# A recurrent block: bias moved into the tanh, x loaded in pieces, one filler per step, another order at the end, and warming products left out of steps that have a filler

## The chip, the cores and the metric

The kernel runs on one NeuronCore of a Trainium2 chip. The metric is the device time of one execution in microseconds (us); before the change three runs gave a median of 304.58 us. TensorE is called PE here (its weight loads have a row of their own, PEld), VectorE is DVE, ScalarE is ACT, GpSimd is POOL and SyncE is SP.

## The reference

A linear recurrence with a tanh, 512 steps long, over a batch of 8 and a width of 128, is followed by a residual, a layer norm, a gated feed-forward part and a second residual with layer norm:

```
u  = x @ Wi.T + bi ;  sp = x @ Ws.T + bs
for t in range(512):
    state = tanh(state @ A.T + u[t] @ B.T) + sp[t]
    y[t]  = state @ C.T
x1  = layernorm(x + y @ Wo.T + bo)
out = layernorm(x1 + (silu(x1 @ wg.T) * (x1 @ wu.T)) @ wd.T)     # int8-like weights times 1/127
```

Only the loop over t is serial. Everything in float32; the input is (8, 512, 128), the hidden width is 384.

## The kernel before, in words

**Folding.** The kernel keeps h = tanh(...) in place of the state. With state = h + sp, the argument of the next tanh is A h + (A Ws) x[t-1] + (B Wi) x[t] + constant. The products A Ws and B Wi are formed once at the start (`AWs_T`, `BWi_T`), and all that depends on x is computed ahead for 16 steps at a time.

**Blocks and steps.** The 512 steps are cut into 32 blocks ("periods") of 16 steps; a block holds 16 x 8 = 128 columns. `pre[parity]` is a PSUM bank that holds the ahead-computed part of a block. A step is `chain_step` on PE (A times the last h, 8 columns, added into `pre`), then `chain_tanh` on ACT, which writes 8 columns of `h`; PE's next `chain_step` waits for it (`h_ready`), ACT's next tanh waits for PE (`z_ready`).

**Fillers.** All other products are put on PE between two chain steps, by hand: behind the chain step of step i stands a list of "if i == ..." lines. Such a product of 128 columns is a filler here: `mix_h`, `mix_x`, `mix_bias` (the attention output and residual), `pre_x`, `pre_prev_x`, `pre_bias` (the next block's ahead part), `transpose_x1`, `gate`, `up`, `down`, `residual` (the feed-forward part of earlier blocks). `pre_bias` adds the constant of the tanh's argument, spread over 128 columns (`z_wide`), by a product with the identity.

**Warming products.** `keep_warm(n)` multiplies a bfloat16 tile that nobody reads, n columns wide; its result goes to a bank of its own. It stands in every step but the ninth of each period (WARM = 448 columns), in the first period with some extra ones.

**by_columns.** Every product is four instructions of 32 output rows each. In the trace a float32 product is 8 PE and 8 PEld instructions, a bfloat16 one 4 and 4.

**Program.** Periods 0 to 3 are straight code, periods 4 to 29 are a loop of two periods per turn (`Fori`), periods 30 and 31 and the end are straight code again. In the trace the straight stretch and the loop's first turn end with period 5.

**Loads.** SP issues `wc` (A, B, Wi, Ws and the two bias columns, 257 KB), `wo`, the row of bo, and then all of x but the first two blocks in one transfer of 1920 KB. ACT issues the first two blocks of x and the integer weights.

**Other engines.** DVE does the layer norms, the copy of the transposed x1, and the gate's products (`hidden`: `gt`, then `hid`). POOL does the inverse roots and copies x into `x_blk`. ACT does three gate tanhs per period behind chain tanhs 13 to 15. SP stores one block of output per period.

**The end.** After the last chain tanh, PE does `mix_h(1)` (the last block's attention output), a warming product, `residual`, three `down`, eight warming products (TAIL_WARM), and then `transpose_x1`, which waits for the last block's first layer norm; gates, ups, downs, the second norm and the store follow.

Of the kernel before, what the change touches and what calls it, by code (L numbers as in the profile page):

```python
# [33 lines left out]
X_CHUNKS = [(0, 2 * BLK), (2 * BLK, SEQ * BATCH)]  # L34
TAIL_WARM = 8
# [4 lines left out]
def post_ln_recurrent_block(nc, x_t, w_chain, w_out, bo_row, w_gate_up, w_down, out):  # L40
# [5 lines left out]
    with ctx:  # L46
# [25 lines left out]
        z_wide = sb("z_wide", [D, BLK])  # L72
        bs_wide, bi_wide = sb("bs_wide", [D, BLK]), sb("bi_wide", [D, BLK])
        out_rows = sb("out_rows", [BLK, D])
        warm = sb("warm", [128, 512], mybir.dt.bfloat16)
# [19 lines left out]
        warm_ps = bank("warm_ps")  # L95

# [6 lines left out]
        wc_loaded, wo_loaded, ffn_loaded = sem("wc_loaded"), sem("wo_loaded"), sem("ffn_loaded")  # L103
        x_loaded = [sem(f"x_loaded{i}") for i in range(len(X_CHUNKS))]
        warm_ready = sem("warm_ready")
# [27 lines left out]
        def _(sp):  # L133
            sp.dma_start(wc[:], w_chain[:, :]).then_inc(wc_loaded, 16)
            sp.dma_start(wo[:], w_out[:, :]).then_inc(wo_loaded, 16)
            sp.dma_start(bo_rows[:], bo_row[:, :].broadcast_to([BLK, D])).then_inc(wo_loaded, 16)
            a, b = X_CHUNKS[1]
            sp.dma_start(x_sb[:, a:b], x_t[:, a:b]).then_inc(x_loaded[1], 16)
# [5 lines left out]
            with nc.sync.Fori(0, NBLK // 2) as j:  # L144
                store(j * 2, 0)
                store(j * 2 + 1, 1)
            for parity in range(2):
                sp.wait_ge(y_stored[parity], 16 * (NBLK // 2))

        @block.gpsimd  # L150
        def _(pool):
# [21 lines left out]
            pool.wait_ge(x_loaded[0], 16)  # L173
            nc.gpsimd.tensor_copy(x_blk[:, 0, BATCH:BATCH + BLK], x_sb[:, 0:BLK]).then_inc(x_blk_ready, 1)
            copy_x(1, 1, first=True)
            pool.wait_ge(x_loaded[1], 16)
            pool.wait_ge(half_ready, 1)

            def period(k, parity):
# [7 lines left out]
            with nc.gpsimd.Fori(1, NBLK // 2 - 1) as j:  # L187
                period(j * 2, 0)
                period(j * 2 + 1, 1)
# [7 lines left out]
        def _(act):  # L197
            a, b = X_CHUNKS[0]
            act.dma_start(x_sb[:, a:b], x_t[:, a:b]).then_inc(x_loaded[0], 16)
# [3 lines left out]
            def chain_tanh(k, i, parity):  # L203
# [3 lines left out]
                                     TANH).then_inc(h_ready, 1)  # L207
# [6 lines left out]
            def period(k, parity, ffn=True):  # L214
                for i in range(STEPS):
                    chain_tanh(k, i, parity)
                    if ffn and 13 <= i < 13 + HT:
                        gate_tanh(k - 1, i - 13)

            period(0, 0, ffn=False)  # L220
# [5 lines left out]
            period(LAST, 1)  # L226
            for j in range(HT):
                gate_tanh(LAST, j, gate_ps=last_gate[j], tile=j)


        @block.tensor
        def _(pe):
# [21 lines left out]
            def pre_prev_x(k, parity):  # L254
                by_columns(pre[parity][:, 0:BLK], AWs_T, x_blk[:, parity, 0:BLK],
                           start=False, stop=False)

            def pre_bias(parity):
                by_columns(pre[parity][:, 0:BLK], ident[:], z_wide[:], start=False, stop=True)
# [48 lines left out]
            def period(k, parity, ffn_down=2, nxt=True):  # L308
# [31 lines left out]
            pe.wait_ge(warm_ready, 1)  # L340
# [3 lines left out]


            pe.wait_ge(wc_loaded, 16)
            by_columns(gate_ps[:, 0:D], Wi, B_T, start=True, stop=True).then_inc(products, 1)
            by_columns(up_ps[:, 0:D], Ws, A_T, start=True, stop=True).then_inc(products, 1)
            pe.wait_ge(wide_ready, 2)
            by_columns(pre[0][:, 0:BLK], B_T, bi_wide[:], start=True, stop=False)  # L350
            by_columns(pre[0][:, BATCH:BLK], A_T, bs_wide[:, 0:BLK - BATCH], start=False, stop=False)
            pe.wait_ge(folded, 1)
            pe.wait_ge(x_loaded[0], 16)
            by_columns(pre[0][:, 0:BLK], BWi_T, x_sb[:, 0:BLK], start=False, stop=False)
            pe.wait_ge(folded, 2)
            by_columns(pre[0][:, BATCH:BLK], AWs_T, x_sb[:, 0:BLK - BATCH], start=False, stop=True).then_inc(z_ready, 1)

            for i in range(1, STEPS):
                chain_step(0, i, 0)
                keep_warm(WARM // 2 if i in (11, 15) else WARM)  # L360
                if i in (6, 7, 10, 12, 13, 14):
                    keep_warm(192)
# [4 lines left out]
                if i == 3:  # L367
                    pe.wait_ge(consts_ready, 2)
                    by_columns(mix_ps[:, 0:BLK], A_T, bs_wide[:], start=True, stop=False)
# [232 lines left out]
```

## Time and profile before

| what | value |
|---|---|
| time, median of 3 runs | 304.58 us (303.89 to 305.21) |
| the profiled execution's own time | 304.31 us |
| its span in the trace | 302.3 us |
| PE busy | 97% of the span |
| DVE, ACT busy | 36% each |
| POOL busy | 15% |
| mean granted TensorE clock | 0.994 of full |

The span runs from the first to the last thing in the trace; 2.0 us of the execution's time lie around it. The busy share of PE counts modelled ends of pipelined products, so it does not say that PE is the limit. The granted clock is a share of full speed: 1.00 is 2.4 GHz, 0.50 is 1.2 GHz.

### The profile page before, as it was taken

The page shows a single profiled execution, that of the slowest core. Times are in us where ns is not written, and L with a number is a line of the kernel's source. Part 1 is how long each engine was busy: PE and PEld are TensorE (multiplying, and loading weights), DVE is VectorE, ACT ScalarE, POOL GpSimd, SP SyncE. Part 2 cuts the span into 40 slices and gives each one's busy share as a digit, 9 for nine tenths or more (in the row PEclk, how much of TensorE's full clock was granted, in tenths as well). Part 3 has the DMA queues.
Part 4 walks back from the last instruction along what each step waited for, and adds up shares of the span by engine and source line. Part 5 has one row for each costly group of instructions (what it writes and reads, how often), then busy time and mean ns, then how long its engine had stood idle before and what let it go on. Part 6 is the DMA issues. An engine that isn't in the chain of part 4 may idle for free.

```text
span 302.3 us, 23840 instructions
## 1 busy us (share of the span) xinstructions
PE 292.4 (97%) x10536; PEld 189.9 (63%) x10536; DVE 109.3 (36%) x367; ACT 108.3 (36%) x609; POOL 43.9 (15%) x103
## 2 busy tenths in 40 slices
PE   7799998999999999999999999999999999999994
PEld 4456665666666666666666666666666666666563
DVE  1123323333324333433343343324333433343343
ACT  1233332333333333333333333333333333333320
POOL 1011111011111101111110111111101111110120
PEclk9889999999999999999999999999999999999999
DMA  6500000000000000000000000000000000000000
GB/s 195 226 2 7 14 12 6 13 11 9 9 9 0 9 9 9 9 9 9 9 0 9 9 9 9 9 9 0 9 9 9 9 9 9 9 0 13 13 13 17
DMA packets 5639, 5.61 MB, mean 19 GB/s; under 512 B 624, under 2 KB 5232, under 8 KB 5488
## 3 DMA queue, kind: packets, MB, share of 16 engines
q1 hardware_dynamic: 5184, 4.53, 4.7%
q10 hardware_dynamic: 432, 0.72, 0.7%
q8 instruction: 21, 0.34, 0.5%
q14 instruction: 2, 0.02, 0.0%
HBM read 3.15 MB, written 2.10 MB: 17 GB/s over the span
## 4 chain that ended last, share of the span: by engine, by line
PE 94%; issue 3%; DMA 1%; DVE 1%; ACT 0%; POOLq 0%; POOL 0%; DVEq 0%
PE warm_ps L238 33%; PE pre_even L238 14%; PE pre_odd L238 14%; PE down_ps L238 9%; PE gate_ps L238 7%; PE mix_ps L238 7%; PE up_ps L238 7%; PE x1T_ps L238 2%; DMA wc<-w_chain 1%; ACT h L205 0%; POOLq L46 0%; DVE gt L472 0%; DVE hid L476 0%; POOL rs L163 0%; DVE y L445 0%
## 5 line engine op out<-in xcount | busy, mean ns | idle before, releaser
L238 PE MATMUL warm_ps<-warm 128*32 128x448 bf16 (+3 forms) x2032 | 186.4, 353 | 1.4 <-DVE warm L501 1.2
L205 ACT ACTIVATE h<-pre_even 128x8 f32<-128x8 f32 x256 | 45.3, 177 | 94.3 <-PE pre_even L238 94.3
L205 ACT ACTIVATE h<-pre_odd 128x8 f32<-128x8 f32 x256 | 45.3, 177 | 87.1 <-PE pre_odd L238 87.1
L163 POOL TENSOR_TENSOR rs<-rs,minus_half 128x1 f32<-128x1 f32 x64 | 35.1, 548 | 234.6 <-DVE rs L441 234.6
L238 PE MATMUL pre_even<-h,wc 128*32 128x8 f32 x2040 | 64.4, 187 | 1.3 <-issue 1.0
L238 PEld LDWEIGHTS pre_even<-h,wc 128*32 128x32 f32 x2040 | 41.3, 108 | 38.0 <-ACT h L205 5.8
L238 PE MATMUL pre_odd<-h,wc 128*32 128x8 f32 x2048 | 64.2, 186 | 0.3
L238 PEld LDWEIGHTS pre_odd<-h,wc 128*32 128x32 f32 x2048 | 40.9, 108 | 36.4 <-ACT h L205 2.8
L238 PEld LDWEIGHTS warm_ps<-warm 128*32 128x32 bf16 x2032 | 60.9, 100 | 3.5 <-issue 1.4
L472 DVE SCALAR_TENSOR_TENSOR gt<-th,gate_ps 128x384 f32<-128x384 f32 x31 | 17.2, 554 | 61.9 <-ACT th L211 61.9
L238 PE MATMUL down_ps<-wd,hid 128*32 128x128 f32 x768 | 38.1, 271 | 0.5 <-DVE hid L476 0.5
L238 PE MATMUL gate_ps<-x_T,wgu 128*32 128x128 f32 x752 | 38.0, 271 | 0.0
L238 PE MATMUL up_ps<-x_T,wgu 128*32 128x128 f32 x752 | 37.7, 271 | 0.0
L465 DVE COPY x_T<-x1T_ps 128x128 f32<-128x128 f32 x32 | 9.3, 292 | 60.7 <-PE x1T_ps L238 60.7
L238 PEld LDWEIGHTS gate_ps<-x_T,wgu 128*32 128x32 f32 x752 | 24.2, 108 | 5.6
L238 PEld LDWEIGHTS down_ps<-wd,hid 128*32 128x32 f32 x768 | 24.4, 108 | 5.4 <-DVE hid L476 0.8
L238 PEld LDWEIGHTS up_ps<-x_T,wgu 128*32 128x32 f32 x752 | 24.2, 108 | 5.6
L211 ACT ACTIVATE th<-gate_ps 128x128 f32<-128x128 f32 x94 | 25.6, 272 | 0.0
L445 DVE TENSOR_SCALAR x<-mix_ps,mv,rs 128x128 f32<-128x128 f32 x32 | 13.1, 409 | 20.6 <-POOL rs L163 20.6
L445 DVE TENSOR_SCALAR y<-down_ps,mv,rs 128x128 f32<-128x128 f32 x32 | 13.1, 409 | 20.6 <-POOL rs L163 20.6
L476 DVE TENSOR_TENSOR hid<-gt,up_ps 128x384 f32<-128x384 f32 x31 | 17.2, 554 | 1.1
L437 DVE BATCH_NORM_AGGREGATE mv<-stats 128x2 f32<-128x6 f32 x64 | 11.7, 182 | 6.0
(78 smaller groups left out, 222.5 us busy)
## 6 DMA issues: line engine op xcount, KB each, us to landing
out<-y SPq DMA_DIRECT2D x32, 64.0 KB, 1.5
x_sb<-x_t SPq DMA_DIRECT2D x1, 1920.0 KB, 11.1
wgu_int<-w_gate_up ACTq DMA_DIRECT2D x1, 384.0 KB, 4.6
wc<-w_chain SPq DMA_DIRECT2D x1, 257.0 KB, 3.7
wd_int<-w_down ACTq DMA_DIRECT2D x1, 192.0 KB, 6.4
x_sb<-x_t ACTq DMA_DIRECT2D x1, 128.0 KB, 3.9
wo<-w_out SPq DMA_DIRECT2D x1, 128.0 KB, 3.9
bo_rows<-bo_row SPq DMA_DIRECT2D x1, 64.0 KB, 6.2
```

The lines of the kernel that those rows point to most:

```text
L163: nc.gpsimd.tensor_tensor(rs[:, n, 1:2], rs[:, n, 0:1], minus_half[:], ALU.pow).then_inc(root_ready, 1)
L205: nc.scalar.activation(h[:, parity, i * BATCH:(i + 1) * BATCH], pre[parity][:, i * BATCH:(i + 1) * BATCH], TANH).then_inc(h_ready, 1)
L211: nc.scalar.activation(th[:, j, :], gate_ps[:, j * BLK:(j + 1) * BLK], TANH, scale=0.5).then_inc(th_ready, 1)
L238: last = mm(out[c:c + WIDE], weights[:, c:c + WIDE], moving, start=start, stop=stop, skip_group_check=True)
L437: return signal(nc.vector.bn_aggr(mv[:, n, :], stats[:, n, :]))
L445: nc.vector.tensor_scalar(dst, v, mv[:, n, 0:1], rs[:, n, 1:2], ALU.subtract, ALU.mult).then_inc(done, 1)
L465: nc.vector.tensor_copy(x1_T[:], x1T_ps[:, 0:BLK]).then_inc(x1T_copied, 1)
L472: gated = signal(nc.vector.scalar_tensor_tensor(out=gt[:], in0=th[:], scalar=1.0, in1=tiles(gate_ps), op0=ALU.add, op1=ALU.mult))
L476: nc.vector.tensor_tensor(hid[:], gt[:], tiles(up_ps), ALU.mult).then_inc(hid_ready, 1)
```

## The change

1. **Bias.** The tanh's constant is no longer added on PE. `pre_bias`, `z_wide` and `bi_wide` go; two columns, `first_bias` and `step_bias`, are computed at the start, and every chain tanh gets one as its bias operand. In the kernel before, the bias of the instruction is the constant 0.0 inside the instruction; now it is a column of 128 values in memory.
2. **Start.** `wc` comes in three parts with semaphores of their own; the first tanh is computed from a product of 8 columns in a bank of its own (`first_ps`); the warming tile is a ready constant, so that PE no longer waits for DVE's memset.
3. **x in pieces.** Four blocks are loaded at the start (256 KB), and after each even store two more blocks (128 KB), 13 times, in a loop on SP. POOL waits for them (`x_streamed`).
4. **One filler per step.** The 16 remaining fillers of a period are laid out anew, one behind each chain step. The gate tanhs stand one step earlier (12 to 14), in the last period two (11 to 13).
5. **Warming products.** In periods 2 to 30 only the last step keeps one. Period 1 has them in four steps that have no filler and in the last. In period 0 each step keeps one of 448 columns, the extra ones go. The last period has one, in a step without a filler.
6. **End.** `residual(30)` moves into the last step of the last period; the warming product behind `mix_h(1)` goes; TAIL_WARM is 4; the last store is split in two halves, one issued by SP and one by ACT.

How the order of instructions moves. PE, in the loop's second period, steps 8 and 9 (`pre_odd` is the chain step), before:

```order
L238 MATMUL pre_odd<-h,wc 32x8 x4
L238 MATMUL x1T_ps<-ident,x 32x128 x4
L238 MATMUL mix_ps<-out_rows,ident 32x128 x4
L246 REGISTER_ALU
L238 MATMUL pre_odd<-h,wc 32x8 x4
L238 MATMUL warm_ps<-warm 32x448 x4
L238 MATMUL mix_ps<-mix_x_T,x_blk 32x128 x4
```

and of the change, steps 7 to 9 of the same period:

```order
L262 MATMUL pre_odd<-h,wc 32x8 x4
L262 MATMUL x1T_ps<-ident,x 32x128 x4
L270 REGISTER_ALU
L262 MATMUL pre_odd<-h,wc 32x8 x4
L262 MATMUL mix_ps<-out_rows,ident 32x128 x4
L270 REGISTER_ALU
L262 MATMUL pre_odd<-h,wc 32x8 x4
L262 MATMUL gate_ps<-x_T,wgu 32x128 x4
```

The transposition and `mix_bias` have a step each, `mix_x` has gone to the last step, and no warming product stands between a chain step and its filler.

ACT at the start of the program, with what each instruction waits for (`h` is the chain's tanh), before:

```order
L199 DMA x_sb<-x_t 128x256
L200 DMA wgu_int<-w_gate_up 128x768
L201 DMA wd_int<-w_down 128x384
L205 ACT_TABLE_LOAD
L205 ACTIVATE h<-pre_even 128x8 [waits z_ready] x16
```

and of the change:

```order
L215 DMA x_sb<-x_t 128x256
L216 DMA wc<-w_chain 128x128
L217 DMA wgu_int<-w_gate_up 128x768
L218 DMA wd_int<-w_down 128x384
L239 ACT_TABLE_LOAD [waits z_ready]
L239 ACTIVATE h<-x1T_ps,bias 128x8 [waits folded]
L222 ACTIVATE h<-pre_even,bias 128x8 [waits z_ready,folded]
```

The tanhs have a second input, `bias`. The load of the function table now stands behind the wait for the first product (`z_ready`), because the first tanh has two waits and the load stands right ahead of it; before it waited for nothing.

PE from the last step to the last block's transposition, before:

```order
L238 MATMUL pre_odd<-h,wc 32x8 x4
L238 MATMUL warm_ps<-warm 32x448 x4
L238 MATMUL up_ps<-x_T,wgu 32x128 x4
L238 MATMUL mix_ps<-WoC_T,h 32x128 x4
L238 MATMUL warm_ps<-warm 32x512 x4
L238 MATMUL down_ps<-ident,x_T 32x128 x4
L238 MATMUL down_ps<-wd,hid 32x128 x12
L238 MATMUL warm_ps<-warm 32x512 x32
L238 MATMUL x1T_ps<-ident,x 32x128 x4
```

and of the change:

```order
L262 MATMUL pre_odd<-h,wc 32x8 x4
L262 MATMUL down_ps<-ident,x_T 32x128 x4
L262 MATMUL mix_ps<-WoC_T,h 32x128 x4
L262 MATMUL down_ps<-wd,hid 32x128 x12
L262 MATMUL warm_ps<-const-bfloat16-1.0 32x512 x16
L262 MATMUL x1T_ps<-ident,x 32x128 x4
```

The residual (`down_ps<-ident,x_T`) stands ahead of `mix_h` now, and half of the warming products ahead of the transposition are gone.

The core of the diff:

```
@@ sync engine
-            sp.dma_start(wc[:], w_chain[:, :]).then_inc(wc_loaded, 16)
+            sp.dma_start(wc[:, D:3 * D], w_chain[:, D:3 * D]).then_inc(bw_loaded, 16)
+            sp.dma_start(wc[:, 3 * D:4 * D + 2], w_chain[:, 3 * D:4 * D + 2]).then_inc(ws_loaded, 16)
...
-            a, b = X_CHUNKS[1]
-            sp.dma_start(x_sb[:, a:b], x_t[:, a:b]).then_inc(x_loaded[1], 16)
+            sp.dma_start(x_sb[:, 2 * BLK:AHEAD * BLK], x_t[:, 2 * BLK:AHEAD * BLK]).then_inc(x_streamed, 16)
...
+            def load_pair(j):
+                sp.wait_ge(x_streamed, (j + 1) * 16)
+                at = bass.ds((j * 2 + AHEAD) * BLK, 2 * BLK)
+                sp.dma_start(x_sb[:, at], x_t[:, at]).then_inc(x_streamed, 16)
+            with nc.sync.Fori(0, (NBLK - AHEAD) // 2) as j:
+                store(j * 2, 0)
+                load_pair(j)
+                store(j * 2 + 1, 1)
...
@@ scalar engine
-                                     TANH).then_inc(h_ready, 1)
+                                     TANH, bias=step_bias).then_inc(h_ready, 1)
...
+            act.wait_ge(folded, 2)
+            act.wait_ge(z_ready, 1)
+            nc.scalar.activation(h[:, 0, 0:BATCH], first_ps[:, 0:BATCH], TANH,
+                                 bias=first_bias).then_inc(h_ready, 1)
...
@@ tensor engine
                 for i in range(STEPS):
                     chain_step(k, i, parity)
-                    if i != 8:
+                    if i == STEPS - 1 or not ffn_down and 1 <= i < 5:
                         keep_warm(WARM)
-                    if not ffn_down and 4 <= i < 8:
-                        keep_warm(192)
                     if i == 0:
                         mix_h(1 - parity)
-                    if i == 1 and nxt:
+                    if i == 1 and ffn_down:
+                        residual(k - 2, first=(ffn_down == 1))
+                    if 2 <= i < 2 + HT and ffn_down:
+                        down(k - 2, i - 2)
+                    if i == 5:
                         pre_x(k + 1, 1 - parity)
-                    if i == 2 and nxt:
+                    if i == 6:
                         pre_prev_x(k + 1, 1 - parity)
-                    if i == 3 and nxt:
-                        pre_bias(1 - parity)
-                    if i == 4 and ffn_down:
-                        residual(k - 2, first=(ffn_down == 1))
-                    if 5 <= i < 5 + HT and ffn_down:
-                        down(k - 2, i - 5)
+                    if i == 7:
+                        transpose_x1(k - 1, 1 - parity)
                     if i == 8:
-                        transpose_x1(k - 1, 1 - parity)
                         mix_bias()
-                    if i == 9:
+                    if 9 <= i < 9 + HT:
+                        gate(k - 1, i - 9)
+                    if 12 <= i < 12 + HT:
+                        up(i - 12)
+                    if i == STEPS - 1:
                         mix_x(k, parity)
-                    if 10 <= i < 10 + HT:
-                        gate(k - 1, i - 10)
-                    if 13 <= i < 13 + HT:
-                        up(i - 13)
...
             mix_h(1)
-            keep_warm(512)
-            residual(LAST - 1)
             for j in range(HT):
                 down(LAST - 1, j)
```

## Rows read from the trace of the kernel before

**Rows 1.** Timeline of one step in the loop: start us, us, engine, line, operation.

```profile
152.60 0.25 PE L238 MATMUL pre_even<-h,wc 128*32 128x8 f32 x8
152.69 0.37 PE L238 MATMUL warm_ps<-warm 128*32 128x448 bf16 x4
152.88 0.40 PE L238 MATMUL pre_odd<-x_blk,prev_x_T 128*32 128x128 f32 x8
152.92 0.18 ACT L205 ACTIVATE h<-pre_even 128x8 f32<-128x8 f32 x1 [0.37 <-PE pre_even L238]
```

**Rows 2.** Timeline, a step of the last period without a filler, and the next.

```profile
282.89 0.25 PE L238 MATMUL pre_odd<-h,wc 128*32 128x8 f32 x8
...
283.44 0.16 PEld L238 LDWEIGHTS pre_odd<-h,wc 128*32 128x32 f32 x8 [0.37 <-ACT h L205]
```

**Rows 3.** Timeline of ACT: first chain tanh of periods 2, 6 and 10.

```profile
27.32 0.18 ACT L205 ACTIVATE h<-pre_even 128x8 f32<-128x8 f32 x1 [0.20 <-PE pre_even L238]
...
64.55 0.18 ACT L205 ACTIVATE h<-pre_even 128x8 f32<-128x8 f32 x1 [0.24 <-PE pre_even L238]
...
99.46 0.18 ACT L205 ACTIVATE h<-pre_even 128x8 f32<-128x8 f32 x1 [0.22 <-PE pre_even L238]
```

**Rows 4.** The page's instruction queue, and windows 46.93:50.78 (busy us, instructions by engine).

```profile
q8 instruction: 21, 0.34, 0.5%
...
46.93:50.78 3.85, 3.43 (x124) 2.29 (x125) 0.90 (x3) 1.06 (x6) 0.46 (x1) 1.00 0.02 4
```

**Rows 5.** Chain, DMA, windows (clock, DMA share, GB/s last) and ACT, 8 to 19 us.

```profile
11.78 1.75 issue
...
x_sb<-x_t SPq DMA_DIRECT2D x1, 1920.0 KB, 11.1
...
14.00:15.00 1.00, 1.00 (x28) 0.84 (x21) 0.13 (x1) 0.21 (x2) 0.00 (x0) 0.50 0.09 16
...
11.43 0.18 ACT L205 ACTIVATE h<-pre_even 128x8 f32<-128x8 f32 x1 [0.37 <-PE pre_even L238]
...
14.97 0.18 ACT L205 ACTIVATE h<-pre_even 128x8 f32<-128x8 f32 x1 [0.73 <-PE pre_even L238]
...
15.56 0.18 ACT L205 ACTIVATE h<-pre_even 128x8 f32<-128x8 f32 x1 [0.41 <-PE pre_even L238]
...
18.60 0.18 ACT L205 ACTIVATE h<-pre_odd 128x8 f32<-128x8 f32 x1 [0.47 <-PE pre_odd L238]
```

**Rows 6.** Windows, near the end of the span: PE busy first, granted clock third last.

```profile
299.00:300.00 1.00, 0.00 (x0) 0.00 (x0) 0.27 (x2) 0.00 (x0) 0.55 (x1) 1.00 0.00 0
```

**Rows 7.** Timeline of the start.

```profile
2.21 1.28 ACT L205 ACT_TABLE_LOAD   x1 [2.21 <-issue]
...
5.24 0.29 DVE L508 COPY prev_x_T<-gate_ps 128x128 f32<-128x128 f32 x1
...
7.07 0.18 ACT L205 ACTIVATE h<-pre_even 128x8 f32<-128x8 f32 x1 [3.58 <-PE pre_even L238]
```

**Rows 8.** Groups of instructions by line: busy us, mean ns of one.

```profile
L205 ACT ACTIVATE h<-pre_even 128x8 f32<-128x8 f32 x256 | 45.3, 177 | 94.3 <-PE pre_even L238 94.3
...
L465 DVE COPY x_T<-x1T_ps 128x128 f32<-128x128 f32 x32 | 9.3, 292 | 60.7 <-PE x1T_ps L238 60.7
...
L445 DVE TENSOR_SCALAR y<-down_ps,mv,rs 128x128 f32<-128x128 f32 x32 | 13.1, 409 | 20.6 <-POOL rs L163 20.6
```

**Rows 9.** Timeline of the end, from the last `mix_h` to the last transposition.

```profile
291.06 0.42 PE L238 MATMUL mix_ps<-WoC_T,h 128*32 128x128 f32 x8
...
291.80 0.55 DVE L476 TENSOR_TENSOR hid<-gt,up_ps 128x384 f32<-128x384 f32 x1
...
292.27 0.29 DVE L431 BATCH_NORM_STATS2 stats<-mix_ps 128x6 f32<-128x128 f32 x1
...
293.77 0.38 DVE L445 TENSOR_SCALAR x<-mix_ps,mv,rs 128x128 f32<-128x128 f32 x1
...
294.81 0.40 PE L238 MATMUL x1T_ps<-ident,x 128*32 128x128 f32 x8
```

More of the change, by code:

```diff
@@ L142, in store @@
                 sp.dma_start(out[bass.ds(k * BLK, BLK), :], y[:, parity, :]).then_inc(y_stored[parity], 16)
-            with nc.sync.Fori(0, NBLK // 2) as j:
+            def load_pair(j):
[6 more added lines that the diff above has]
+                store(j * 2 + 1, 1)
+            with nc.sync.Fori((NBLK - AHEAD) // 2, NBLK // 2 - 1) as j:
                 store(j * 2, 0)
                 store(j * 2 + 1, 1)
-            for parity in range(2):
-                sp.wait_ge(y_stored[parity], 16 * (NBLK // 2))
+            store(LAST - 1, 0)
+            sp.wait_ge(y_ready, LAST + 1)
+            sp.dma_start(out[LAST * BLK:LAST * BLK + BLK // 2, :], y[0:BLK // 2, 1, :]).then_inc(y_stored[1], 16)
+            sp.wait_ge(y_stored[0], 16 * (NBLK // 2))
+            sp.wait_ge(y_stored[1], 16 * (NBLK // 2 + 1))
         @block.gpsimd
@@ L188, in _ @@
                 period(j * 2, 0)
-                period(j * 2 + 1, 1)
+                period(j * 2 + 1, 1, loads=j)
             period(LAST - 1, 0)
@@ L212, in gate_tanh, with period @@
                                      scale=0.5).then_inc(th_ready, 1)
-            def period(k, parity, ffn=True):
-                for i in range(STEPS):
+            def period(k, parity, gates_at=12, first=0):
+                for i in range(first, STEPS):
                     chain_tanh(k, i, parity)
-                    if ffn and 13 <= i < 13 + HT:
-                        gate_tanh(k - 1, i - 13)
-            period(0, 0, ffn=False)
+                    if gates_at and gates_at <= i < gates_at + HT:
+                        gate_tanh(k - 1, i - gates_at)
+            act.wait_ge(folded, 2)
+            act.wait_ge(z_ready, 1)
+            nc.scalar.activation(h[:, 0, 0:BATCH], first_ps[:, 0:BATCH], TANH,
+                                 bias=first_bias).then_inc(h_ready, 1)
+            act.wait_ge(folded, 4)
+            period(0, 0, gates_at=None, first=1)
             period(1, 1)
@@ L336, in period, with last_period @@
-                    if 13 <= i < 13 + HT:
-                        up(i - 13)
-            pe.wait_ge(warm_ready, 1)
+                    if 9 <= i < 9 + HT:
[3 more added lines that the diff above has]
+                    if i == STEPS - 1:
+                        mix_x(k, parity)
+            def last_period():
+                for i in range(STEPS):
+                    chain_step(LAST, i, 1)
+                    if i == 5:
+                        keep_warm(WARM)
+                    if i == 0:
+                        mix_h(0)
+                    if i == 1:
+                        residual(LAST - 2)
+                    if 2 <= i < 2 + HT:
+                        down(LAST - 2, i - 2)
+                    if i == 6:
+                        transpose_x1(LAST - 1, 0)
+                    if i == 7:
+                        mix_bias()
+                    if 8 <= i < 8 + HT:
+                        gate(LAST - 1, i - 8)
+                    if 11 <= i < 11 + HT:
+                        up(i - 11)
+                    if i == 14:
+                        mix_x(LAST, 1)
+                    if i == 15:
+                        residual(LAST - 1)
@@ L350, in _ @@
[L350 to L351 removed]
             pe.wait_ge(folded, 1)
[L353 to L356, printed above, removed]
+            pe.wait_ge(x_loaded, 16)
@@ new lines, in _ @@
+            by_columns(first_ps[:, 0:BATCH], BWi_T, x_sb[:, 0:BATCH], start=True, stop=True).then_inc(z_ready, 1)
+            by_columns(mix_ps[:, 0:1], B_T, bi_col, start=True, stop=False)
+            by_columns(mix_ps[:, 0:1], A_T, bs_col, start=False, stop=True).then_inc(products, 1)
+            by_columns(pre[0][:, BATCH:BLK], BWi_T, x_sb[:, BATCH:BLK], start=True, stop=False)
+            pe.wait_ge(folded, 3)
+            by_columns(pre[0][:, BATCH:BLK], AWs_T, x_sb[:, 0:BLK - BATCH], start=False, stop=True)
```

94 lines of the change are left out of this document (46 added, 48 removed).

## The prediction

> **What bounds the kernel now.** The page of the profile has PE busy nearly all of the span, which looks like a kernel limited by PE. So I read the timeline of a single step first, and it says otherwise. In a step with a warming product and a filler the chain product starts at 152.60, the warming product at 152.69, the filler at 152.88, and the tanh at 152.92 [rows 1]. So the tanh comes 0.32 us after its chain product, takes 0.18, and 0.045 later the next chain product starts. A step without a filler lasts just as long, 283.44 - 282.89 = 0.55, and there PE's weight loads stood idle for 0.37 [rows 2]. In the loop 64 steps take 99.46 - 64.55 = 34.91 us, 0.545 a step [rows 3]. The step is therefore bounded by the round trip PE, ACT, PE. The warming product and the filler lie in the time in which PE would wait for the tanh. 511 such steps are 279 us, so what can be won lies in steps that last longer than 0.545, ahead of the first and behind the last.
>
> I looked for longer steps in ACT's timeline. There are two places. From period 2 to period 6, 64 steps take 64.55 - 27.32 = 37.23 us, 2.32 more than in the loop [rows 3]. And 8 steps from 11.43 to 18.60 take 7.17 us where 8 x 0.545 = 4.36 would do, 2.81 more [rows 5].
>
> **Waits for code, periods 2 to 5.** Between two of the long steps, 46.93 to 50.78, PE ran 124 products and 125 weight loads, about 250 instructions [rows 4]. The queue that brings instructions moved 0.34 MB in 21 packets, 16 KB each [rows 4]. That fits 256 instructions of 64 bytes to a packet. So PE waits about once per 16 KB of straight code, and one such round takes 3.85 us. A step with a warming product has 8 + 8 instructions for the chain, 4 + 4 for the warming product and 8 + 8 for the filler, 40 in all: 256 last 6.4 steps, or 3.49 us, less than the 3.85 that a refill takes. Without the warming product a step has 32: 256 last 8 steps, or 4.36 us, more than 3.85. The waits should go, with half a microsecond to spare. Bounds are 0 and 2.32; I take 2.3, since the margin exceeds the wait. The loop's later turns have no such waits.
>
> Here a page and a row differ. The Trainium skill, "Runtime: NRT & Kernel Launch", section "Instruction fetch mechanics", says that code comes in blocks of 16 KiB, 256 instructions, fetched while the last one runs, and that crossing a block's end is mostly hidden. The size agrees with the trace; that it is hidden does not, since it costs 2.32 us here. By the page this term would be 0.
>
> **The stall at 11.8 us.** PE issued nothing for 1.75 us [rows 5]. The 1920 KB of x needed 11.1 us from issue to landing [rows 5], so they were still on their way when the stall began, and PE went on at 13.5. I read this as code queued behind x. After it the granted clock is 0.50, 1.2 GHz [rows 5], and steps last longer. With 256 KB at the start instead of 1920 the block of code should come in time. Bounds 0 and 2.81; I take 2.8, as nothing else that large was on its way. The later pieces (128 KB each) are issued behind a store, three periods ahead of their use, so POOL's new wait and what is queued behind it, the inverse roots, see them long landed; on SP the odd store stands behind a wait that was met a pair of periods before. Cost 0; without that cover, a late landing would delay a norm, which has about 1 us to spare ahead of the transposition.
>
> **The end.** Call the last `mix_h` T, 291.06. Now the norm of the last block starts at T + 1.21, since DVE is busy with `hid` until 291.80 + 0.55, T + 1.29, and the transposition follows at T + 3.75 [rows 9]. The gate tanhs come two steps earlier in the last period, so `hid` ends at T + 1.29 - 1.09 = T + 0.2, and the norm can start when `mix_h` is done, about T + 0.5. From the norm's start to the normalized block is 293.77 + 0.38 - 292.27 = 1.88 us [rows 9], which gives T + 2.4. The `down` products end by T + 0.9 and four warming products by about T + 1.8, where eight held the transposition back. So it starts near T + 2.4, 1.35 earlier; at least 0.5 (the earlier `hid` alone), at most 1.4. The rest of the end is unchanged. The store in two halves I put at 0.
>
> **The start.** The loads are smaller, so the first product can start up to 0.5 us earlier, and the first tanh needs one product less. But its table load, 1.28 us and long over at 3.5 now [rows 7], moves behind the wait for that product. From DVE's copy of the folded weights, 5.24 to 5.53 [rows 7], a product and its way to ACT (0.06 + 0.33), then 1.28 and 0.05 of handing over make 7.25, against 7.07 now [rows 7]; with loads 0.4 earlier, 6.85. Around that PE stands idle, and the clock could reach its higher level later. I take 0, bounds 0.5 either way.
>
> **The tanh's bias column.** No row of ACT shows an instruction with such an operand. From below it costs nothing: ACT waits 0.37 us ahead of each tanh and the column never changes [rows 1]. From above I take DVE: a normalization with two such columns takes 409 ns, a copy of the same tile 292 [rows 8], so 58 ns for one, and 511 x 0.058 = 29.9 us. I take 0, since the nearest row is ACT's own tanh of 177 ns [rows 8]; DVE's is another engine and operation.
>
> The Trainium skill, "ScalarE: Activation LUTs", section "What ACT_TABLE_LOAD costs", speaks against this: a tanh with a column for its bias takes about 93 ns longer than one with the number in the instruction. An estimate by that page is 0.638 us a step and some 345 us in all. The 177 ns here is near its figure for the plain form; the other form no run here shows.
>
> **Other edits.** Fillers moved between steps cost nothing while each ends before the tanh does, and one of 0.22 us without a warming product ends sooner than now. The closest order is `hid`: as at the end now it ends 1.29 us behind the start of the next period [rows 9], with gate tanhs a step earlier 0.74, and the first `down` stands at 2 x 0.545 = 1.09, so 0.35 us are left.
>
> **Sum.** The profiled execution took 304.31 us (span 302.3), 0.27 under the median of 304.58. 304.31 - 2.3 - 2.8 - 1.35 - 0 - 0 = 297.9.
>
> **The rivals.**
>
> *The bias column lies on the round trip.* Then each step grows by it: with 58 ns 297.9 + 29.9 = 327.8. It decides from (304.58 - 297.9) / 511 = 13 ns a step on. For it: DVE's rows, where such operands lengthen the instruction. Against: ACT idles ahead of every tanh.
>
> *The clock falls.* Without warming products PE computes for about 0.3 us of each 0.545. A step at 1.2 GHz took 15.56 - 14.97 = 0.59 [rows 5], 0.045 more. If the clock is low for half of some 480 steps, that is 10.8 us and 308.7; for all, 319.5. It decides from 150 steps on. For it: the clock fell after a stall of 1.75 us. Against: from 299 to 300 us PE did nothing and the clock stayed at 1.00 [rows 6], and the changed steps always hold a product. The Trainium skill, "TensorE: Matmul & The Clock Gate", section "A second HAM failure mode: psum-queue depth-cycling", tells of frequent short pauses between products that made the clock swing between its two levels, which is this mechanism.
>
> *The waits for code stay,* because a refill follows the queue and not the count: 297.9 + 2.3 = 300.2. For it: no row shows what starts a refill. Against: waits that come back every 250 instructions. The page named above would have it so.
>
> *The stall stays,* so x was not its cause: 297.9 + 2.8 = 300.7. For it: the loads at the start still come to 1.4 MB by their sizes. Against: that is 1.7 MB less than now.
>
> **How the numbers follow.** I give the forecast 0.43, the bias column 0.25, the clock 0.10, the waits for code 0.08, the stall 0.07, and smaller shifts 0.07. The forecast's own range is 296 to 300 from the bounds of start and end. The two rivals that leave a gain reach to 301, the clock to 309 and beyond, a bias column of up to 30 ns, about a quarter of that case, to 313. So 295.6 to 314 leaves out about 2 in 10. A measurement tells this kernel from no change at about 0.5%, 1.5 us. Faster: 0.43 + 0.08 + 0.07 + 0.03 = 0.61. Slower: 0.25 + 0.08 + 0.02 = 0.35. Same: 0.04.
>
> **What would show it.** The chain tanh's mean duration and the spacing of tanhs in the loop (177 ns and 0.545) decide the bias column; the granted clock by stretch decides the warming products; 64 steps from period 2 to 6 at 34.9 us would show the waits for code gone, and 8 steps around 11 us at 4.4 the stall; the transposition near T + 2.4 the end; the table load's place and the first tanh the start. I am wrong above all if a step gets longer than 0.545.

## The result: 13% slower, by a longer tanh in every step

The changed kernel takes 344.17 us (343.73 to 344.69, 4 runs), the kernel before 304.47 on the same chip (303.89 to 305.21, 4 runs). The ratio is 1.130 (95% interval 1.127 to 1.134). I had forecast 297.9, with 314 as the range's upper end. The profiled execution took 343.73, its span is 342.0, which is 39.7 more than before.

The page of the changed kernel (busy time, share and instructions by engine; the chain that ended last by engine; the queue that brings instructions):

```profile
PE 267.8 (78%) x8508; PEld 125.3 (37%) x8508; DVE 108.8 (32%) x366; ACT 154.2 (45%) x609; POOL 45.2 (13%) x103
...
q8 instruction: 18, 0.29, 0.3%
...
PE 49%; ACT 38%; issue 11%; DVE 0%; POOL 0%; POOLq 0%; DVEq 0%; ACTq 0%
```

PE has 2,000 products less and is no longer busy all the time. ACT has as many instructions as before and 46 us more work, and it now appears in the chain. The groups of instructions on ACT (busy us, mean ns of one) say which instruction that is:

```profile
L222 ACT ACTIVATE h<-pre_odd,bias 128x8 f32<-128x8 f32 x256 | 68.4, 267 | 86.6 <-PE pre_odd L262 86.6
L222 ACT ACTIVATE h<-pre_even,bias 128x8 f32<-128x8 f32 x255 | 68.1, 267 | 86.7 <-PE pre_even L262 86.7
L228 ACT ACTIVATE th<-gate_ps 128x128 f32<-128x128 f32 x94 | 25.2, 268 | 0.0
```

A chain tanh takes 267 ns where it took 177 [rows 8], 90 more, though it reads the same eight columns. The gate tanhs have no column of bias and kept their duration. Next, one step in the loop (timeline: start us, us, engine, line, operation), to hold against [rows 1]:

```profile
150.45 0.25 PE L262 MATMUL pre_even<-h,wc 128*32 128x8 f32 x8
...
150.53 0.41 PE L262 MATMUL down_ps<-wd,hid 128*32 128x128 f32 x8
...
150.77 0.27 ACT L222 ACTIVATE h<-pre_even,bias 128x8 f32<-128x8 f32 x1 [0.37 <-PE pre_even L262]
151.08 0.16 PEld L262 LDWEIGHTS pre_even<-h,wc 128*32 128x32 f32 x8 [0.42 <-ACT h L222]
```

From product to tanh it is 0.32 us as before, and from the tanh's end to the next chain product again some 0.04. Only the tanh itself grew. ACT's wait ahead of it is 0.37 as before: no part of the column's cost is hidden in that wait.

ACT's timeline, the first chain tanhs of periods 2, 6 and 10 [rows 3], then steps 8 and 16 and the window that held the low clock [rows 5] (granted clock third last):

```profile
26.72 0.27 ACT L222 ACTIVATE h<-pre_even,bias 128x8 f32<-128x8 f32 x1 [0.37 <-PE pre_even L262]
...
67.43 0.27 ACT L222 ACTIVATE h<-pre_even,bias 128x8 f32<-128x8 f32 x1 [0.37 <-PE pre_even L262]
...
108.14 0.27 ACT L222 ACTIVATE h<-pre_even,bias 128x8 f32<-128x8 f32 x1 [0.37 <-PE pre_even L262]
...
11.37 0.27 ACT L222 ACTIVATE h<-pre_even,bias 128x8 f32<-128x8 f32 x1 [0.37 <-PE pre_even L262]
...
16.54 0.27 ACT L222 ACTIVATE h<-pre_odd,bias 128x8 f32<-128x8 f32 x1 [0.45 <-PE pre_odd L262]
...
14.00:15.00 1.00, 0.82 (x36) 0.30 (x24) 0.00 (x0) 0.45 (x2) 0.00 (x0) 1.00 0.00 0
```

64 steps take 40.71 us in the straight code (periods 2 to 5) and 40.71 in the loop, 0.636 a step: the waits for code are gone. Steps 8 to 16 take 5.17, which is 8 x 0.636 and 0.08: the stall is gone too, and the granted clock there is 1.00 (2.4 GHz), as in every window that I read.

The start, with [rows 7], and the end, from the last `mix_h`, with [rows 9]:

```profile
4.93 1.28 ACT L239 ACT_TABLE_LOAD   x1 [4.93 <-PE x1T_ps L262]
6.22 0.27 ACT L239 ACTIVATE h<-x1T_ps,bias 128x8 f32<-128x8 f32 x1
...
6.54 0.25 PE L262 MATMUL pre_even<-h,wc 128*32 128x8 f32 x8 [1.17 <-ACT h L239]
...
331.75 0.42 PE L262 MATMUL mix_ps<-WoC_T,h 128*32 128x128 f32 x8
332.24 0.30 DVE L463 BATCH_NORM_STATS2 stats<-mix_ps 128x6 f32<-128x128 f32 x1 [0.48 <-PE mix_ps L262]
...
333.61 0.41 DVE L477 TENSOR_SCALAR x<-mix_ps,mv,rs 128x128 f32<-128x128 f32 x1 [0.20 <-POOL rs L178]
...
334.07 0.43 PE L262 MATMUL x1T_ps<-ident,x 128*32 128x128 f32 x8 [0.37 <-DVE x L477]
...
339.03 0.41 DVE L477 TENSOR_SCALAR y<-down_ps,mv,rs 128x128 f32<-128x128 f32 x1 [0.73 <-POOL rs L178]
339.46 0.53 SPq L161 DMA_DIRECT2D out<-y  x1
339.47 0.56 ACTq L252 DMA_DIRECT2D out<-y  x1
```

The table load now stands behind the wait for the first product, and PE is idle for 1.17 us because of it. Even so the first tanh comes at 6.22 where it came at 7.07. At the end the transposition starts at T + 2.32, where it was T + 3.75. But from the last block's end (339.44) to the end of the span it takes 2.56 us; the kernel before took 2.15 with its store in one piece, as this row of it and its span of 302.3 show:

```profile
299.74 0.41 DVE L445 TENSOR_SCALAR y<-down_ps,mv,rs 128x128 f32<-128x128 f32 x1 [0.73 <-POOL rs L163]
```

The sum over the trace: 510 steps longer by 0.636 - 0.545 give +46.3, waits for code -2.3, stall -2.7, start -0.85, transposition -1.43, store +0.41. That is 39.4 of the 39.7.

### The profile page after: what moved, and what is told of

Its sections match the earlier page's. It is cut to its first block, busy times and chain, and to the rows that moved or that the text cites. A ratio compares the mean times of both kernels' runs of the same rounds, so it can differ in the third digit from the quotient of the medians.

```text
span 342.0 us, 19863 instructions
## 1 busy us (share of the span) xinstructions
PE 267.8 (78%) x8508; PEld 125.3 (37%) x8508; DVE 108.8 (32%) x366; ACT 154.2 (45%) x609; POOL 45.2 (13%) x103
## 4 chain that ended last, share of the span: by engine, by line
PE 49%; ACT 38%; issue 11%; DVE 0%; POOL 0%; POOLq 0%; DVEq 0%; ACTq 0%
ACT h L222 38%; PE pre_odd L262 22%; PE pre_even L262 21%; PE warm_ps L262 3%; PE mix_ps L262 2%; PE down_ps L262 1%; ACT L239 0%; POOL rs L178 0%; PE gate_ps L262 0%; POOLq L46 0%; PE up_ps L262 0%; DVE y L477 0%; DVE x L477 0%; DVE stats L463 0%; PE x1T_ps L262 0%
## 5 line engine op out<-in xcount | busy, mean ns | idle before, releaser
L222 ACT ACTIVATE h<-pre_odd,bias 128x8 f32<-128x8 f32 x256 | 68.4, 267 | 86.6 <-PE pre_odd L262 86.6
L222 ACT ACTIVATE h<-pre_even,bias 128x8 f32<-128x8 f32 x255 | 68.1, 267 | 86.7 <-PE pre_even L262 86.7
L262 PE MATMUL pre_even<-h,wc 128*32 128x8 f32 x2040 | 63.4, 186 | 33.4 <-ACT h L222 1.5
L262 PEld LDWEIGHTS pre_even<-h,wc 128*32 128x32 f32 x2040 | 40.1, 108 | 101.2 <-ACT h L222 99.8
L185 POOL COPY x_blk<-x_sb 128x136 f32 (+1 forms) x31 | 9.2, 297 | 128.7 <-PE mix_ps L262 128.7
L262 PE MATMUL warm_ps<-const-bfloat16-1.0 128*32 128x448 bf16 (+2 forms) x252 | 23.2, 378 | 0.8 <-PEq L625 0.8
L262 PEld LDWEIGHTS down_ps<-wd,hid 128*32 128x32 f32 x768 | 16.0, 112 | 0.1
L262 PEld LDWEIGHTS gate_ps<-x_T,wgu 128*32 128x32 f32 x752 | 15.5, 113 | 0.0
L262 PEld LDWEIGHTS up_ps<-x_T,wgu 128*32 128x32 f32 x752 | 15.5, 113 | 0.0
L262 PE MATMUL down_ps<-ident,x_T 128*32 128x128 f32 x256 | 13.8, 277 | 0.0
```

The costliest lines, as they stand in the source:

```text
L185: nc.gpsimd.tensor_copy(x_blk[:, parity, :], x_sb[:, bass.ds(k * BLK - BATCH, BATCH + BLK)]).then_inc(x_blk_ready, 1)
L222: nc.scalar.activation(h[:, parity, i * BATCH:(i + 1) * BATCH], pre[parity][:, i * BATCH:(i + 1) * BATCH], TANH, bias=step_bias).then_inc( ...
L262: last = mm(out[c:c + WIDE], weights[:, c:c + WIDE], moving, start=start, stop=stop, skip_group_check=True)
```

## The experiments

The theory after the trace: the column of bias lengthens each chain tanh by 90 ns, all of it on the round trip, and the other edits together win about 7 us. The rivals: the absent warming products or the moved fillers make the step longer; or the column is read while ACT waits. The median of the kernel before was 304.6 to 304.9 in all four groups of runs of the experiments.

### The column alone, in the kernel before

```diff
+            zero_col = nc.const_aps.tensor(0.0, [128, 1], fp32)
...
-                                     TANH).then_inc(h_ready, 1)
+                                     TANH, bias=zero_col).then_inc(h_ready, 1)
```

> The kernel before with one edit: the 512 chain tanhs get a column of zeros as their bias, so the result stays the same and every other instruction stays. Theory (a bias column lengthens each chain tanh by about 90 ns, and all of it lies on the round trip of PE and ACT): the chain tanh goes from 177 to about 267 ns, a step grows by about 0.09 us, and the time is about 304.5 + 512 x 0.091 = 351 us. First rival (the slower step of the changed kernel comes from the warming products that are gone, or from what else moved on PE): the column costs nothing here and the time stays near 304.5 us. Second rival (the column is read while ACT waits, so that only part of it shows): between 315 and 340 us.

Measured: 346.16 us (345.66 to 347.54, 4 runs), ratio 1.140 (1.134 to 1.145). The group of the chain tanh, and PE at the place of the stall [rows 5]:

```profile
L206 ACT ACTIVATE h<-pre_even,const-float32-0.0 128x8 f32<-128x8 f32 x256 | 68.4, 267 | 90.5 <-PE pre_even L239 90.5
...
12.74 0.30 PE L239 MATMUL pre_odd<-z_wide,ident 128*32 128x128 f32 x1 [0.79 <-issue]
```

The tanh is 267 ns with every warming product in place, so the column does it and the first rival is out; a step is 0.636, so nothing of it hides and the second is out. My expectation was 5 us too high, and the trace says why. With longer steps the waits for code vanish (64 steps from period 2 take 40.72, as in the loop), which is 2.3 us. The stall is 0.79 in place of 1.75 and the clock stays at 1.00 behind it, so steps 8 to 16 lose 1.0 us in place of 2.8. And the first tanh came at 6.52 in place of 7.07.

### The column off the chain

```diff
                 nc.scalar.activation(th[:, j, :], gate_ps[:, j * BLK:(j + 1) * BLK], TANH,
-                                     scale=0.5).then_inc(th_ready, 1)
+                                     bias=zero_col, scale=0.5).then_inc(th_ready, 1)
```

> The kernel before with a column of zeros as the bias of the 96 gate tanhs alone, which lie beside the chain; the result stays the same. Theory (the column costs only where its tanh lies on the round trip): each gate tanh about 90 ns longer in the profile, and the time within 1 us of 304.5. Rival (ACT's busy time is what counts): 96 x 0.09 = 8.6 us more, about 313 us.

Measured: 304.85 us (303.73 to 306.0, 10 runs), ratio 1.001 (0.999 to 1.004).

```profile
L212 ACT ACTIVATE th<-gate_ps,const-float32-0.0 128x128 f32<-128x128 f32 x94 | 34.0, 362 | 0.0
```

362 ns against 272 in the kernel before: the same 90 ns on a tile 16 times as wide, so it is a cost per instruction. ACT is busy for 9 us more and the time does not move. The place on the round trip decides, not ACT's load.

### Two columns

```diff
-                                     TANH).then_inc(h_ready, 1)
+                                     TANH, bias=zero_col, scale=one_col).then_inc(h_ready, 1)
```

> The kernel before with two columns on the 512 chain tanhs: zeros as the bias and ones as the scale; the result stays the same. Theory that each column is read by itself ahead of the data: chain tanh about 177 + 2 x 90 = 357 ns, time about 304.5 + 2 x 46.5 = 397 us. Rival (both columns are read together, a cost paid once for any column): chain tanh about 267 ns, time about 351 us.

Measured: 392.63 us (392.57 to 392.88, 4 runs), ratio 1.291 (1.286 to 1.297).

```profile
L207 ACT ACTIVATE h<-pre_even,const-float32-0.0,const-float32-1.0 128x8 f32<-128x8 f32 x256 | 91.6, 358 | 90.9 <-PE pre_even L240 90.9
```

177, 267, 358: each column costs 90 ns by itself.

### The changed kernel with the constant on PE

```diff
-            period(0, 0, gates_at=None, first=1)
+            period(0, 0, gates_at=None, first=1, bias=step_bias)
...
-                    if i == STEPS - 1 or not ffn_down and 1 <= i < 5:
+                    if not ffn_down and 1 <= i < 5:
                         keep_warm(WARM)
+                    if i == STEPS - 1:
+                        pre_bias(1 - parity)
```

In period 0 the product for period 1 stands in step 9.

> The changed kernel with the constant of the bias put back on PE from period 1 on: the product that adds it stands in step 15 in the place of that step's warming product, and the chain tanhs of periods 1 to 31 carry an immediate bias again; period 0 keeps the column. x's transfers, the fillers, the absent warming products and the tail stay as changed. Theory (only the column is dear, all other edits together win 6 to 7 us): 344.2 - 496 x 0.091 = about 299 us, range 297 to 300.5, under both kernels. Rival (absent warming products or the moved fillers slow the step): 340 us or more, chain tanh 177 ns and a longer wait of PE elsewhere.

Measured: 299.57 us (299.05 to 300.24, 4 runs), ratio 0.984 (0.980 to 0.989).

```profile
L222 ACT ACTIVATE h<-pre_odd 128x8 f32<-128x8 f32 x256 | 45.4, 177 | 86.3 <-PE pre_odd L262 86.3
...
L222 ACT ACTIVATE h<-pre_even,bias 128x8 f32<-128x8 f32 x15 | 4.0, 267 | 6.4 <-PE pre_even L262 6.4
```

Both durations stand in one kernel. Everything but the column is thus a gain of 5 us, and it would be 1.4 more without the 15 columns of period 0.

### The parts that were to win, one by one

Each was taken back in the kernel with the constant on PE, or made alone in the kernel before.

Warming products back:

```diff
-                    if not ffn_down and 1 <= i < 5:
+                    if i != 8 and i != STEPS - 1:
                         keep_warm(WARM)
```

> The kernel with the constant on PE, and the warming product back in every step that has a filler (all but steps 8 and 15 of a period, as many per step as before). Nothing else differs. Theory (the short waits in the straight-line periods come from PE running through more instructions than its code supply keeps up with at this step length): those waits return in periods 2 to 6 and the time rises by about 2.3 us to about 301.9 us. Rival (the waits went because the order of the fillers changed, or because x no longer holds the DMA engines): the time stays within 0.7 us of 299.6. Second rival (warming products lift the clock): it falls.

Measured: 302.1 us (300.96 to 304.92, 12 runs), ratio 0.993 (0.990 to 0.995). The first chain tanhs of periods 2 and 6 stand 37.71 apart; they were 34.98 apart without the products. So the waits are back.

```profile
25.40 0.18 ACT L222 ACTIVATE h<-pre_even 128x8 f32<-128x8 f32 x1 [0.37 <-PE pre_even L262]
...
63.11 0.18 ACT L222 ACTIVATE h<-pre_even 128x8 f32<-128x8 f32 x1 [0.37 <-PE pre_even L262]
```

The kernel before without them:

```diff
-                    if i != 8:
-                        keep_warm(WARM)
-                    if not ffn_down and 4 <= i < 8:
-                        keep_warm(192)
+                    if i == STEPS - 1 or not ffn_down and 4 <= i < 8:
+                        keep_warm(WARM)
```

> The kernel before with one part of the change alone: no warming product in steps of a period that have a filler, but for its last step (and four in period 1, which has no down products). The bias stays on PE, x stays in one transfer, the fillers keep their order. Theory: the waits of the straight-line periods go, the stall of step 8 stays or shrinks, the clock stays at 1.00: 304.6 - 2.3 = about 302.3 us. Rival (the clock falls for want of PE work): 308 us or more.

Measured: 300.69 us (300.04 to 302.48, 6 runs), ratio 0.989 (0.985 to 0.992). The same two tanhs are 34.98 apart, and the stall stays, 1.63 us at the same product of `z_wide` as before:

```profile
12.51 0.30 PE L238 MATMUL pre_odd<-z_wide,ident 128*32 128x128 f32 x1 [1.63 <-issue]
...
25.55 0.18 ACT L205 ACTIVATE h<-pre_even 128x8 f32<-128x8 f32 x1 [0.20 <-PE pre_even L238]
...
60.53 0.18 ACT L205 ACTIVATE h<-pre_even 128x8 f32<-128x8 f32 x1 [0.29 <-PE pre_even L238]
```

It won 1.6 us more than I expected. Steps 8 to 16 took 6.29 instead of 7.17, since the clock this time stayed at 1.00 behind the stall, and the first tanh came at 6.17 instead of 7.07 with the same code ahead of it. In the other kernels with that start it came at 6.39, 6.52, 6.59 and 7.12, so most of a microsecond of the start is chance.

x streamed, alone in the kernel before:

```diff
-X_CHUNKS = [(0, 2 * BLK), (2 * BLK, SEQ * BATCH)]
+X_CHUNKS = [(0, 2 * BLK), (2 * BLK, AHEAD * BLK)]
...
+                load_pair(j)
```

> The kernel before with one part of the change alone: x in 0.25 MB ahead and 13 pieces of 128 KB fetched after each second store, in place of one transfer of 1.9 MB. Theory (the stall on PE after step 8 is its code waiting behind x's transfer): no wait over 0.5 us without a releaser on PE between 11 and 14 us, clock at 1.00 there, and 304.7 - 2.4 = about 302.3 us; the short waits of the straight-line periods stay. Rival (the stall belongs to the place in the code): it stays at 1.5 to 2.1 us and the time within 0.7 us of 304.7.

Measured: 302.25 us (299.73 to 303.26, 11 runs), ratio 0.992 (0.989 to 0.995). Steps 8 and 16, and the window with the clock:

```profile
10.75 0.18 ACT L218 ACTIVATE h<-pre_even 128x8 f32<-128x8 f32 x1 [0.37 <-PE pre_even L251]
...
15.21 0.18 ACT L218 ACTIVATE h<-pre_odd 128x8 f32<-128x8 f32 x1 [0.46 <-PE pre_odd L251]
...
14.00:15.00 1.00, 0.99 (x48) 0.67 (x44) 0.00 (x0) 0.35 (x2) 0.00 (x0) 1.00 0.00 0
```

4.46 us for 8 steps: no stall, no low clock. The short waits of the straight code stayed, as expected (37.46 us for the 64 steps from period 2). In that kernel x's large transfer was the cause. And the reverse, x's rest in one transfer in the kernel with the constant on PE:

```diff
-            sp.dma_start(x_sb[:, 2 * BLK:AHEAD * BLK], x_t[:, 2 * BLK:AHEAD * BLK]).then_inc(x_streamed, 16)
+            sp.dma_start(x_sb[:, 2 * BLK:SEQ * BATCH], x_t[:, 2 * BLK:SEQ * BATCH]).then_inc(x_streamed, 16)
...
-                load_pair(j)
```

> The kernel with the constant on PE, with x's rest in one transfer of 1.9 MB again in place of 0.25 MB and 13 pieces of 128 KB. Theory (the stall of step 8 to 11 is PE's code waiting behind x's transfer): a wait of 1 to 2 us without a releaser returns on PE between 11 and 14 us, and the time rises by 1.5 to 3 us to about 301 to 302.5 us. Rival (the stall came from the number of PE instructions up to there, and fewer warming products have taken it away): within 0.7 us of 299.6.

Measured: 300.5 us (299.5 to 301.12, 6 runs), ratio 0.986 (0.983 to 0.990). In time a miss, with only 0.9 us lost. But the stall did return, and was short. The weight loads of PE show it (the second row), and the window shows the DMA engines (second last number) still busy with x; the first row is the same place in the kernel before:

```profile
13.53 0.13 PEld L238 LDWEIGHTS pre_odd<-z_wide,ident 128*32 128x32 f32 x1 [2.02 <-issue]
...
12.44 0.09 PEld L250 LDWEIGHTS warm_ps<-const-bfloat16-1.0 128*32 128x32 bf16 x1 [0.41 <-issue]
...
12.00:12.50 0.50, 0.37 (x13) 0.09 (x8) 0.50 (x2) 0.27 (x1) 0.00 (x0) 1.00 0.72 307
```

In all six kernels with x in one transfer (the kernel before, this one, and those with the zero column, the gate column, two columns and no warming products) PE stops behind exactly 223 products and 223 weight loads. None of the eight kernels with x in pieces stops there. The packets of the instruction queue in the traces say why. With x in one transfer the first packet of 16 KB starts at 10.09 to 11.39 us, with x in pieces at 6.40 to 8.57, and in all six kernels PE goes on 2.27 to 2.43 us after that start. Here the packet starts at 10.09, so PE goes on at 12.44, and it had come to the place only at 12.03; in the kernel before it came at 11.51 and went on at 13.53. It came that late mostly because it had waited 0.65 us in step 4 for the output weights behind x. So x's transfer makes the code late, and how long PE stalls depends on when it gets there.

### A better start and store, and a new wait

```diff
+            nc.scalar.activation(early[:], nc.const_aps.tensor(0.0, [128, 1], fp32), TANH)
...
+                if i == 3:
+                    pe.wait_ge(z_wide_ready, 1)
+                    pe.wait_ge(h_ready, i)
+                    pre_bias(0, i)
...
+            store(LAST, 1)
```

> The kernel with the constant on PE and three more edits: a tanh of one column of zeros at the very start of ACT, so that its table is loaded while PE waits for the weights; the constant added by PE from step 3 of period 0 on (13 tanhs without the column); the last store in one piece on SP again. Expected: table off the path 1.0 to 1.2 us, 13 x 0.09 = 1.2 less 0.35 for the product that now stands in front of step 3, store 0.4: about 299.6 - 2.3 = 297.3 us. Rival (the first tanh waits for something else as long as for the table, and the store's two halves were no slower): 298.5 to 299.6.

Measured: 299.78 us (299.68 to 300.05, 6 runs), ratio 0.984 (0.981 to 0.987): no gain over the kernel with the constant on PE, and 2.5 us above the forecast. The start did win: the first tanh is at 5.11, the second at 6.22 (6.92 in the changed kernel). Spacings of the chain tanhs in the whole trace showed where it went. At 12 turns of PE's loop a step is 0.27 us longer. Around one turn:

```profile
75.77 0.18 ACT L223 ACTIVATE h<-pre_odd 128x8 f32<-128x8 f32 x1 [0.20 <-PE pre_odd L263]
76.03 0.29 PEld L263 LDWEIGHTS pre_even<-h,wc 128*32 128x32 f32 x5
...
76.23 0.12 PEld L263 LDWEIGHTS pre_even<-h,wc 128*32 128x32 f32 x3
...
76.50 0.18 ACT L223 ACTIVATE h<-pre_even 128x8 f32<-128x8 f32 x1 [0.55 <-PE pre_even L263]
```

The eight weight loads of one chain product are torn into five and three. None of the edits lies in the loop. But 17 instructions more stand ahead of it, so it begins at instruction 2253 of PE's program instead of 2236. Three kernels test the place. One takes a single instruction out:

```diff
                 if i == 3:
-                    pe.wait_ge(z_wide_ready, 1)
                     pe.wait_ge(h_ready, i)
...
+                if i == 2:
+                    pe.wait_ge(z_wide_ready, 1)
```

> The kernel of the start and store edits (table early, the constant on PE from step 3 on, one last store) with one PE instruction less ahead of PE's loop: a wait that stood by itself is taken along by a product that had none. That kernel waited 0.27 us at each of 12 turns of its loop, 3.2 us in all, where the kernel with the constant on PE waits at none. Theory (the place of the loop's first instruction in PE's program decides: 2253 there, 2236 in the kernel without the waits, 2252 here): the waits at the turns go, and the time is 299.8 - 3.2 = about 296.5 us. Rival (the waits come from the work or its timing, which is unchanged): within 0.7 us of 299.8.

Measured: 299.58 us (299.09 to 300.99, 6 runs), ratio 0.983 (0.980 to 0.986). The waits stayed, 0.27 at each turn: 2252 is no better than 2253. The next has the loop at 2236 again:

```diff
-                keep_warm(WARM)
+                if i not in (6, 9):
+                    keep_warm(WARM)
```

> The same as the kernel with one PE instruction less, and two warming products less in period 0 (steps 6 and 9, which have a filler), so that PE's loop begins at instruction 2236, where it begins in the kernel with the constant on PE. Theory (place): no waits at the turns, about 296.5 us, and the same as 2252 if both places are good. Rival (work or timing): about 299.8 us.

Measured: 296.93 us (296.51 to 297.43, 6 runs), ratio 0.975 (0.971 to 0.978). No turn waits, and 64 steps are back at 34.97:

```profile
58.60 0.18 ACT L223 ACTIVATE h<-pre_even 128x8 f32<-128x8 f32 x1 [0.43 <-PE pre_even L263]
...
93.57 0.18 ACT L223 ACTIVATE h<-pre_even 128x8 f32<-128x8 f32 x1 [0.39 <-PE pre_even L263]
```

And the shift alone, in the kernel with the constant on PE:

```diff
                 keep_warm(WARM)
+                if i in (10, 11):
+                    keep_warm(64)
```

> The kernel with the constant on PE and two short warming products (64 columns) more in steps 10 and 11 of period 0, which lie in time that PE waits for the tanh; they move the first instruction of PE's loop from 2236 to 2252 in its program, and nothing else changes. Theory (place): about 0.27 us of wait at each of 12 turns of the loop, 299.6 + 3.2 = about 302.8 us. Rival (the waits at the turns came from the other edits, the tanh at the start or the single last store): within 0.7 us of 299.6.

Measured: 302.19 us (301.82 to 302.89, 6 runs), ratio 0.991 (0.989 to 0.994), and 0.27 us at the turns. The place is the cause. (12 x 0.27 is 3.2, and the times differ by 2.6: in the profiled execution without the shift the first eight steps had taken 5.94 us, with it 5.15.) Why a place costs, and which places are good, stays open: loops that began at 2236, 2234, 2196, 2306, 2540 and 2642 showed no such waits.

## Why the prediction was wrong

**The step that failed** is the tanh's bias column: "I take 0, since the nearest row is ACT's own tanh of 177 ns". That row shows the form without a column; it says nothing of what a column adds. The lower bound leaned on ACT's wait of 0.37 us ahead of each tanh, in which it could have read a column that never changes. None of the cost falls into that wait: the tanh starts when its product is there and only then takes 90 ns longer. The upper bound, 58 ns from DVE's rows, was also too low, so no choice between the two could have reached the result, and the range ended 30 us short of it. The sum with the measured term is 297.9 + 511 x 0.091 = 344.4, against 344.17 measured; it comes that close because the start (-0.85) and the store (+0.41), both put at 0, offset each other in part.

The rival "the bias column lies on the round trip" had the mechanism right and the price too low, 327.8.

The Trainium skill, "ScalarE: Activation LUTs", section "What ACT_TABLE_LOAD costs", gives about 93 ns for each such operand. The traces agree: 90 for one, 181 for two, and 90 on the wider gate tile. The estimate that I had worked out from it, some 345 us, was right.

**The waits for code, -2.3: right,** and by the mechanism given. 40 instructions a step last 256 / 40 x 0.545 = 3.49 us, less than the 3.85 of a refill [rows 4], and wait (kernel before, and again with the products put back). At 32 a step, or at 40 with a step of 0.636 (4.07 us), nothing waits. The traces show the refills themselves: in the kernel before, PE's weight loads wait without a releaser until 54.44, 57.94 and 61.62 us, 248 and 250 products and weight loads apart, and each of these waits ends 2.3 to 2.5 us after a 16 KB packet of the instruction queue starts. The size is that of one execution: the same 64 steps lost 3.7 us in the kernel with the gate column (38.64) and 2.5 with x in pieces (37.46). The Trainium skill, "Runtime: NRT & Kernel Launch", section "Instruction fetch mechanics", has the crossing of a block mostly hidden; the traces show when it is: when a block's instructions last longer than its refill (3.49 us waits, 4.07 does not; no run lies between).

**The stall, -2.8: right in size** (-2.7) and in mechanism. In the changed kernel the first packet of code starts at 7.96 us and PE passes the place at 11.15; in the kernel before it starts at 11.17. The size is partly luck: behind the stall the profiled execution had the clock at 0.50, while the kernels with the gate column and without warming products, with the same PE code up to there and the clock at 1.00, lost 1.7 and 1.9 us in steps 8 to 16.

**The clock** stayed at 1.00 in the changed kernel with PE busy for 78% of the span, and also in the kernel before without its warming products. That rival is out.

**The end, -1.35:** measured -1.43, just past its bound of 1.4, the transposition at T + 2.32 for T + 2.4. The step that missed there is the store in two halves, put at 0: +0.41.

**The start, 0:** measured -0.85, outside its bounds of 0.5. The first tanh came between 6.17 and 7.12 in six kernels with the old start and between 6.22 and 6.60 in five with the new one, so a gain of the start is not shown. The table load stands where it was foreseen, 1.28 us in front of the first tanh.

**The other edits at 0:** the spacing of the tanhs is 0.636 in both stretches, so neither the fillers, nor `hid`, nor the new waits of SP and POOL reach the chain.

Taken together, the changed kernel without its column should have been at 297.9, plus 15 columns in period 0 (1.35) and the store (0.4): 299.65. The kernel with the constant on PE took 299.57. That the two agree to 0.1 is partly luck: the sum leaves out the start, and the profiled execution of that kernel took 5.94 us for its first eight steps where the changed kernel took 5.15.

## What to carry to other kernels

Where a step is a round trip between two engines, look at the form of each instruction on it: an operand that moves from the instruction to a column, 90 ns here, is paid in every step, while the same operand on an instruction beside the chain cost nothing that could be measured. When no row shows an operation, the nearest row without it is no estimate of what it adds; measure it by itself first, which here was an edit of two lines. And when an edit ahead of a loop wins nothing, compare the turns of the loop in both traces before giving up the edit.

## What the runs showed of the hardware

- The place of PE's loop in its program changed the time by 2.6 us in a kernel of 300 (302.19 and 299.57), 0.27 at each of 12 turns. The instruction queue moved 18 packets in both, none of them between 63 and 274 us, while 11 of the 12 turns ran; so nothing was fetched anew at a turn.
- With x in one transfer of 1.9 MB the first 16 KB packet of the instruction queue started at 10.09 to 11.39 us in six kernels, with x in pieces at 6.40 to 8.57 in eight. Where PE ran out of code it went on 2.27 to 2.43 us after the packet's start.
- The last store in two halves on two queues took 0.4 us longer from the block's end to the span's end than in one piece (2.56 against 2.15; 2.04 when put back in one piece).
- A table load stands right ahead of the first tanh, behind its waits. A tanh of one column at the start took it off the path: the first chain tanh came at 5.11, 5.33 and 5.15 us in three kernels, where the changed kernel had 6.22.
